# Products through the chunk inverses: tiles of 64 rows by 64 columns in place of 32 by 32

## The chip, the cores and the metric

One core of a Trainium2 chip runs the whole program. The metric is the device time of one execution in microseconds (us); the kernel before is given by the median of three runs and by one profiled execution. The engines are TensorE (PE; its weight loads are listed apart as PEld), VectorE (DVE), ScalarE (ACT), GpSimd (POOL), and SyncE (SP), which only issues transfers.

## The reference

The input x has 8 batches of 1024 tokens with 256 numbers each. A layer of gated delta attention with 16 heads of 16 numbers comes first, a layer of 8 experts after it; each is added to x through a layer norm.

```python
def step(S, inp):                       # one token; S is 16x16 for each batch and head
    q_t, k_t, v_t, a_t, b_t = inp
    Sk = jnp.einsum('bhij,bhj->bhi', S, k_t)
    a = a_t[..., None, None]
    b = b_t[..., None, None]
    S = a * (S - b * Sk[..., :, None] * k_t[..., None, :]) + b * v_t[..., :, None] * k_t[..., None, :]
    o = jnp.einsum('bhij,bhj->bhi', S, q_t)
    return (S, o)
...
x = x + _layernorm(_L0_attn_ref(_layernorm(x, axis=-1), ...), axis=-1)
x = x + _layernorm(_L0_ffn_ref(_layernorm(x, axis=-1), ...), axis=-1)
```

The attention first norms x, and projects q, k and v; q and k get length one. In the second layer every expert takes the 1024 tokens with the highest scores, norms them, and applies two matrices with a gelu between them. All numbers are float32.

## The kernel before

The program has three parts one behind the other: `attention`, `routing` (which tokens go to which expert) and `experts`. The change is in `attention`.

**Chunks and units.** The 1024 tokens are cut into NW = 8 windows of 128 tokens, a window into CW = 8 chunks of C = 16 tokens. A chunk of one half of the heads (8 heads, 128 partitions) of one batch is a unit; a window has UN = 2 x 8 x 8 = 128 units. In a chunk the recurrence over 16 tokens is a triangular system for each head; `inverses` works its inverse out on VectorE. The inverses are transposed by TensorE (`back`) into PSUM (`PP`), and from there copied into `T_bd`, which is the same memory as `K_bd`. `K_bd` is laid out as 128 partitions by [unit, m, 16]: for m = 0 the numbers of the even heads stand and those of the odd heads are zero, for m = 1 the other way round (a product with `parmask`). So the 32 partitions of two heads and the 32 adjacent numbers [m, 16] are a matrix with two blocks of 16x16.

**The products.** `through_inverse(w, c)` multiplies these for chunk c with two sets of 16 columns of `LPK`. It goes over the 16 units of the chunk, and `tiles` makes four matmuls of 32 rows by 32 columns out of each, one for every 32 partitions: 64 matmuls, each of which stands as two in the trace. `T_bd` is the weight side, the 32 columns of `LPK` move. ScalarE copies the results to `M1`. Chunk 0 has its own routine, `first_through_inverse`, at the end of the turn before; chunks 1 to 7 run in the turn of the window.

**The turn.** The engines run lists of instructions written out by hand, in `turn(w, ...)` of each engine's block; semaphores hold an engine until a count is reached. In turn w the recurrence of window w runs (chunk by chunk: `predictions`, VectorE's `values`, `changes`, VectorE's `states`), together with the output projection of window w - 1 (`out_project`), keys, queries and chunk products of window w + 1 (`keys_queries`, `sums_of_squares`, `chunk_product`, `inverses`, `back`) and norm, transposition and gates of window w + 2 (`first_norm` writes `XN`, `transpose_x`, `gates`). `XN` is a tile of its own, as is `xfT`, which holds the transposed output of the attention (`take_normed`) and then the scores of window w - 1 (`take_scores`), until SyncE has stored them.

**The copies.** `first_inverses` (ScalarE) copies chunk 0 of both halves of the rows, with two masks each. `other_inverses` copies chunks 1 to 7, ScalarE for the first eight rows t of each inverse and VectorE for the last eight, two masks each: 896 numbers in every partition, of which neighbours are written 128 bytes apart.

The line numbers in the rows are those of this kernel: L1059 is the matmul in `tiles`, L1064 the one-column matmul in `carry` that takes a wait, L1109 the gates, L1135 `keys_queries`, L1157 `sums_of_squares`, L1268 `out_project`, L1203 the transposes, L504 and L868 the copies in `other_inverses`.

Of the kernel before, what the change touches and what calls it, by code (L numbers as in the profile page):

```python
# [26 lines left out]
ACT = mybir.ActivationFunctionType  # L27
AX_X = mybir.AxisListType.X

P = 128  # L30
B, T, D = 8, 1024, 256
H, DH = 16, 16
C = 16
NW = T // P
CW = P // C
HALF = 2
HG = H // HALF
KD = D // P
COLS = B * P
UN = HALF * B * CW  # L40
# [45 lines left out]
def attention(nc, sem, x, wqkvT, wgT, bg, wbT, bb, woutT, gateT, x1_scr, xf_scr, z_scr, g_scr, ident, blkones):  # L86
# [5 lines left out]
    def sb(name, shape, dt=F32):  # L92
        return ctx.enter_context(nc.sbuf_tensor(name, shape, dt))

    with ctx:
# [10 lines left out]
        ones = sb("ones", [1, NC])  # L106
        bdmask = sb("bdmask", [P, HG])
        parmask = sb("parmask", [P, 2])
        nparmask = sb("nparmask", [P, 2])
        delta = sb("delta", [P, C])  # L110
        causal = sb("causal", [P, C])
# [3 lines left out]
        half_ln = sb("half_ln", [P, 1])  # L115

        X = sb("X", [P, B, D])
        XN = sb("XN", [P, B, D])
        XF = sb("XF", [P, B, D])
        xnT = sb("xnT", [P, KD, COLS])  # L120

# [5 lines left out]
        LPK = sb("LPK", [P, UN, 3, C])  # L127

        XT = sb("XT", [P, HG, C, C])
        sub = sb("sub", [P, (C // 2 - 1) * (C // 2) * HG])  # L130
        xfT = sb("xfT", [P, KD, COLS])
        K_bd = sb("K_bd", [P, UN, 2, C])
        K_rows = sb("K_rows", [P, UN // NQ, 2, C])
        cgS = sb("cgS", [P, UN])
        eKP = sb("eKP", [P, UN])
# [15 lines left out]
        flat = lambda t: t[:].rearrange("p a b c -> p (a b c)")  # L151
        SQ = flat(XT)[:, 0:COLS]
        RS = flat(K_rows)
        zsb = xfT[0:E, 0, :]
        T_bd = K_bd
        O = XF[:].rearrange("p b d -> p (b d)").rearrange("p (f n) -> p f n", f=HALF)
        VT = A[:].rearrange("p b d -> p (b d)").rearrange("p (f n) -> p f n", f=HALF)

# [3 lines left out]
        step_bank = lambda f, c: chain[2 * f + c % 2]  # L162
        ring = lambda n: PP[1][:, n % 2, :]
# [8 lines left out]
        s = {n: sem(n) for n in names}  # L172

        def wait(eng, name, n):
            if n > 0:
                eng.wait_ge(s[name], n)
# [4 lines left out]
        def fb(t):  # L181
            return t.rearrange({2: "p (g c) -> p g c", 3: "p (g c) t -> p g c t", 4: "p (g c) m t -> p g c m t"}[len(t.shape)],
                               c=CW)
# [10 lines left out]
        def pair(t):  # L194
            return t.rearrange("p m t -> p (m t)")

        def inverse_part(m, j, cs):

            return (fb(T_bd[:, :, m, 8 * j:8 * j + 8])[:, :, cs].rearrange("p g c t -> p t g c"),
                    PP[j][:].rearrange("p z (t g c) -> p (z t) g c", g=2 * B, c=CW)[:, :, :, cs])  # L200

        def halves(t):
            return t.rearrange("p (z n) -> p z n", z=2)
# [128 lines left out]
        def _(pool):  # L332
# [30 lines left out]
                nc.gpsimd.tensor_tensor(parmask[:], parmask[:], bdmask[:, h:h + 2], ALU.add).then_inc(s["i_par"], 1)  # L363
            pool.wait_ge(s["i_par"], 3)
            nc.gpsimd.tensor_scalar(nparmask[:], parmask[:], -1.0, 0.0, ALU.mult, ALU.add).then_inc(s["i_par"], 1)

            for h in range(HG):
                sel(out=delta[:], in_=delta[:], compare_op=ALU.not_equal, fill=1.0, base=-h * C, pattern=[[-1, C]],
# [68 lines left out]
        def _(act):  # L437
            act.preload_act_table_set("natural_log_exp_and_others")
            act.wait_ge(s["i_zero"], 9)
            act.wait_ge(s["i_par"], 4)  # L440

            def inv_std(k, v):

# [16 lines left out]
            def inverse_norms(v, j):  # L460
                wait(act, "ss_cl", v * 4 + j + 1)
                nc.scalar.activation(RS, RS, ACT.Ln, scale=NORM2_SCALE).then_inc(s["ss_ln"], 1)
                wait(act, "ss_ln", v * 4 + j + 1)
                nc.scalar.activation(RS, RS, ACT.Exp, scale=-0.5, bias=half_ln[:]).then_inc(s["rs_rdy"], 1)

# [24 lines left out]
            def first_inverses(v):  # L490

                wait(act, "kk_ps", v * 8 + 8)
                wait(act, "k_rows", v * NQ + 4)
                for j in range(2):
                    wait(act, "tb_ps", v * 2 + j + 1)
                    for m in range(2):
                        dst, src = inverse_part(m, j, slice(0, 1))
                        last = nc.scalar.activation(dst, src, ACT.Copy, scale=parmask[:, m:m + 1])
                last.then_inc(s["tq_sb"], 1)

            def other_inverses(v):
                for m in range(2):
                    dst, src = inverse_part(m, 0, slice(1, CW))
                    last = nc.scalar.activation(dst, src, ACT.Copy, scale=parmask[:, m:m + 1])  # L504
                last.then_inc(s["ta_sb"], 1)

            def take_output(w, c):
# [19 lines left out]
            def take_normed(p, i):  # L527
                if i == 0:
                    wait(act, "z_st", p * 16)
                wait(act, "xt_ps", p * 4 + i + 1)  # L530
                nc.scalar.activation(xfT[:, i // 2, i % 2 * 512:(i % 2 + 1) * 512], ring(i), ACT.Copy
                                     ).then_inc(s["xt_sb"], 1)
# [50 lines left out]
            def turn(w, prev, cur, nxt, nxt2):  # L583
                p, v, u = w - 1, w + 1, w + 2
                if cur:
                    other_inverses(w)
# [54 lines left out]
                if prev:  # L641
                    take_normed(p, 0)
# [6 lines left out]
                if prev:  # L649
                    take_normed(p, 1)  # L650
                    take_normed(p, 2)
                    take_normed(p, 3)
# [50 lines left out]
        def _(dve):  # L703
            tt, ts, stt = nc.vector.tensor_tensor, nc.vector.tensor_scalar, nc.vector.scalar_tensor_tensor
# [2 lines left out]
                nc.vector.memset(S_bd[:, f], 0.0).then_inc(s["s_bd"], 1)  # L707
            dve.wait_ge(s["i_diag"], 4)
            dve.wait_ge(s["i_late"], 1)
            dve.wait_ge(s["i_par"], 4)  # L710

            def moments(k, v, src):

# [9 lines left out]
            def normed(k, v, src, dst, rdy):  # L723

                wait(dve, f"n{k}", 2 * v + 2)
                for b in range(B):
                    last = ts(dst[:, b, :], src(b), mv[k][:, b, 0:1], rstd[k][:, b:b + 1], ALU.subtract, ALU.mult)  # L727
                last.then_inc(s[rdy], 1)
# [4 lines left out]

            def first_norm(u):
                wait(dve, "xnT_ps", u * 2)
                normed(0, u, lambda b: X[:, b, :], XN, "xn_rdy")

            def values(w, c):
# [29 lines left out]
            def clamp_squares(v, j):  # L768
# [3 lines left out]
                else:  # L772
                    wait(dve, "kq_n", v * 4 + j)
                ts(halves(RS), PP[0][:], NORM2_MIN, None, ALU.max).then_inc(s["ss_cl"], 1)  # L774

            def norm_kq(v, j):
                kq, f = ORDER[j]
                wait(dve, "rs_rdy", v * 4 + j + 1)
                tt(MV[v % 2][:, f, kq, :], MV[v % 2][:, f, kq, :], RS, ALU.mult).then_inc(s["kq_n"], 1)

# [80 lines left out]
            def other_inverses(v):  # L861

                wait(dve, "kk_ps", v * 8 + 8)
                wait(dve, "tb_ps", v * 2 + 2)
                wait(dve, "tq_sb", v + 1)
                for m in range(2):
                    dst, src = inverse_part(m, 1, slice(1, CW))
                    last = ts(dst, src, parmask[:, m:m + 1], None, ALU.mult)  # L868
                last.then_inc(s["td_sb"], 1)

            def cumulate(u):
# [31 lines left out]
            def turn(w, prev, cur, nxt, nxt2):  # L903
# [3 lines left out]
                if cur:  # L907
                    other_inverses(w)
                    values(w, 0)
                    states(w, 0)  # L910
# [56 lines left out]
                if nxt2:  # L967
                    first_norm(u)
# [83 lines left out]
        def _(pe):  # L1052
            mm = nc.tensor.matmul

            def tiles(out, lhsT, rhs):

                for q in range(NT):
                    r = slice(q * TILE, (q + 1) * TILE)
                    last = mm(out[r], lhsT[r], rhs[r], start=True, stop=True)  # L1059
                return last  # L1060

            def carry(spot):

                mm(spot, ident[:, 0:1], ident[:, 0:1], start=True, stop=True)  # L1064
# [112 lines left out]
            def first_through_inverse(v):  # L1177

                wait(pe, "tq_sb", v + 1)
                wait(pe, "kp_rdy", (v + 1) * NQ)  # L1180
                wait(pe, "ot_sb", v * 2 * CW)
                carry(step_bank(0, 1)[0:1, 0, 2, 0:1])
                for g in range(2 * B):
                    last = tiles(step_bank(g // B, 1)[:, g % B, 2:4, :], pair(T_bd[:, g * CW]), LPK[:, g * CW, 0:3:2])
                last.then_inc(s["t_ps"], 1)

            def through_inverse(v, c):

                if c == 1:
                    wait(pe, "ta_sb", v + 1)  # L1190
                    wait(pe, "td_sb", v + 1)
                if c >= 3:
                    wait(pe, "m1_rdy", v * CW + c - 1)
                carry(ring(c)[0:1, 0:1])
                for g in range(2 * B):
                    u = g * CW + c
                    last = tiles(ring(c)[:, g * 2 * C:(g + 1) * 2 * C], pair(T_bd[:, u]), LPK[:, u, 0:3:2])
                last.then_inc(s["t_ps"], 1)

            def four(out, src):  # L1200

                for t in range(4):
                    last = nc.tensor.transpose(out[:, t * P:(t + 1) * P], src(t), ident[:])  # L1203
                return last
# [20 lines left out]
            def transpose_x(u, k, z):  # L1225
                if z == 0:
# [3 lines left out]
                    else:  # L1230
                        wait(pe, "xnT_sb", u * 2 + 1)
                last = four(PP[0][:, z, :], lambda t: XN[:, 4 * z + t, k * P:(k + 1) * P])
                if z == 1:
# [39 lines left out]
            def turn(w, prev, cur, nxt, nxt2):  # L1273
# [18 lines left out]
                if cur:  # L1292
                    through_inverse(w, 1)
                if prev:
                    out_project(p, 1)
                if cur:
                    through_inverse(w, 2)
# [123 lines left out]
                if nxt:  # L1421
                    first_through_inverse(v)
# [534 lines left out]
```

## Time and profile before

| | us |
|---|---|
| median of 3 runs | 1965.96 |
| lowest and highest run | 1950.74, 1975.74 |
| the profiled execution, its own time | 1941.76 |
| its span, first to last instruction | 1940.0 |
| PE busy in the span | 1513.6 |
| DVE busy | 1127.2 |
| ACT busy | 627.2 |
| POOL busy | 458.0 |

The span is that of the profiled execution, and busy times are those of its instructions; where several instructions of an engine run at once the time counts once. The mean granted clock of TensorE was 0.844. "Idle before" is the time for which an engine did nothing ahead of an instruction, with what ended it; "issue" there means that the profile shows nothing that the engine waited for.

### The profile page before, as it was taken

The page shows a single profiled execution, that of the slowest core. Times are in us where ns is not written, and L with a number is a line of the kernel's source. Part 1 is how long each engine was busy: PE and PEld are TensorE (multiplying, and loading weights), DVE is VectorE, ACT ScalarE, POOL GpSimd, SP SyncE. Part 2 cuts the span into 40 slices and gives each one's busy share as a digit, 9 for nine tenths or more (in the row PEclk, how much of TensorE's full clock was granted, in tenths as well). Part 3 has the DMA queues.
Part 4 walks back from the last instruction along what each step waited for, and adds up shares of the span by engine and source line. Part 5 has one row for each costly group of instructions (what it writes and reads, how often), then busy time and mean ns, then how long its engine had stood idle before and what let it go on. Part 6 is the DMA issues. An engine that isn't in the chain of part 4 may idle for free. (4 is left out here: it accounts for less than half of the span.)

```text
span 1940.0 us, 80725 instructions
## 1 busy us (share of the span) xinstructions
PE 1513.6 (78%) x37666; PEld 1040.0 (54%) x37666; DVE 1127.2 (58%) x2679; ACT 627.2 (32%) x941; POOL 458.0 (24%) x400
## 2 busy tenths in 40 slices
PE   4767788787887788888888776743399999999960
PEld 2345565565565565565465455522266666666650
DVE  2573776875874785686685585546624354343226
ACT  1434234234233243334334323120222322223207
POOL 1110212212212212211121121110432333333227
PEclk9887868979878878889888787665599999999985
DMA  2120021121111111112111100142324443323138
GB/s 66 49 48 26 20 54 47 49 50 48 42 43 47 41 36 53 53 28 58 58 29 47 54 20 16 58 155 68 115 39 122 128 119 82 84 78 84 22 83 286
DMA packets 107579, 126.38 MB, mean 65 GB/s; under 512 B 23020, under 2 KB 98540, under 8 KB 107116
## 3 DMA queue, kind: packets, MB, share of 16 engines
q1 hardware_dynamic: 94956, 104.42, 17.8%
q0 software_dynamic: 12288, 16.79, 5.1%
q8 instruction: 296, 4.85, 1.0%
q14 instruction: 39, 0.32, 0.1%
HBM read 86.32 MB, written 43.25 MB: 67 GB/s over the span
## 5 line engine op out<-in xcount | busy, mean ns | idle before, releaser
L1931 PE MATMUL e_pO<-w,hT 128*128 128x256 f32 x1024 | 224.3, 380 | 6.2 <-ACT hT L1745 6.2
L1920 PE MATMUL e_pH<-yT,w 128*128 128x512 f32 x512 | 224.6, 597 | 0.9 <-ACT yT L1730 0.9
L1931 PEld LDWEIGHTS e_pO<-w,hT 128*128 128x128 f32 x1024 | 193.4, 190 | 38.5 <-ACT hT L1745 12.8
L1850 DVE TENSOR_TENSOR O<-e_pO,b 128x256 f32<-128x256 f32 x64 | 27.1, 423 | 274.1 <-PE e_pO L1931 274.1
L386 POOL TENSOR_TENSOR GST<-ST_bd,eGC 128x256 f32<-128x256 f32 x128 | 79.9, 631 | 405.1 <-DVE ST_bd L761 405.1
L1706 POOL DMA_INDIRECT acc_scr<-O,idx x64 | 110.9, 1733 | 214.7 <-DVE O L1852 210.4
L1920 PEld LDWEIGHTS e_pH<-yT,w 128*128 128x128 f32 x512 | 97.3, 191 | 118.0 <-issue 116.4
L1135 PE MATMUL pp<-xnT,w_sb 128*128 128x512 f32 x256 | 148.3, 721 | 8.4 <-DVE K_rows L774 5.8
L746 DVE SCALAR_TENSOR_TENSOR V2T<-chain,parmask,VT_bd 128x128 f32<-128x128 f32 x256 | 75.7, 336 | 132.1 <-PE chain L1059 131.4
L1059 PE MATMUL chain<-M,V_bd 32*32 32x32 f32 x8192 | 113.8, 205 | 34.2 <-issue 34.1
L1745 ACT ACTIVATE hT<-e_pH,b_sb 128x512 f32<-128x512 f32 x128 | 88.0, 687 | 159.6 <-PE e_pH L1920 159.6
L1059 PE MATMUL chain<-MV,S_bd 32*32 32x32 f32 x8192 | 118.6, 210 | 20.4 <-issue 19.8
L1059 PE MATMUL pp<-LPK,K_bd 32*32 32x32 f32 x7168 | 88.5, 202 | 50.2 <-issue 49.6
L1059 PE MATMUL pp<-MV,K_bd 32*32 32x32 f32 x8192 | 97.0, 200 | 36.3 <-issue 35.8
L394 POOL TENSOR_TENSOR K_rows<-K_rows 128x512 f32<-128x512 f32 x32 | 41.8, 1307 | 349.3 <-DVE K_rows L823 349.3
L1059 PEld LDWEIGHTS chain<-M,V_bd 32*32 32x32 f32 x8192 | 95.6, 117 | 39.5 <-issue 35.0
L761 DVE SCALAR_TENSOR_TENSOR ST_bd<-chain,parmask,GST 128x128 f32<-128x128 f32 x256 | 75.5, 335 | 70.9 <-PE chain L1059 65.5
L1059 PEld LDWEIGHTS chain<-MV,S_bd 32*32 32x32 f32 x8192 | 99.8, 121 | 28.3 <-issue 23.4
L403 POOL TENSOR_TENSOR A<-A,X 128x2048 f32<-128x2048 f32 x7 | 50.3, 7187 | 265.8 <-DVE A L727 265.8
L1059 PEld LDWEIGHTS pp<-LPK,K_bd 32*32 32x32 f32 x7168 | 77.2, 113 | 57.0 <-issue 54.7
L1059 PEld LDWEIGHTS pp<-MV,K_bd 32*32 32x32 f32 x8192 | 85.6, 112 | 41.1 <-issue 38.7
L511 ACT ACTIVATE MV<-chain 128x256 f32<-128x256 f32 x128 | 45.6, 382 | 145.1 <-DVE ST_bd L761 145.1
(213 smaller groups left out, 2651.9 us busy)
## 6 DMA issues: line engine op xcount, KB each, us to landing
X<-in_x SPq DMA_DIRECT2D x64, 256.0 KB, 2.9
R<-g_scr SPq DMA_DIRECT2D x16, 512.0 KB
RB<-g_scr SPq DMA_DIRECT2D x16, 512.0 KB
x_scr<-A SPq DMA_DIRECT2D x32, 256.0 KB, 2.5
xf_scr<-XF SPq DMA_DIRECT2D x32, 256.0 KB, 2.9
w<-in_fc1T SPq DMA_DIRECT2D x8, 1024.0 KB, 5.0
w<-in_fc2T SPq DMA_DIRECT2D x8, 1024.0 KB, 7.6
x_sb<-x_scr SPq DMA_DIRECT2D x8, 1024.0 KB, 12.9
```

The lines of the kernel that those rows point to most:

```text
L386: nc.gpsimd.tensor_tensor(GST[:, f].rearrange("p b m i -> p b (m i)"), ST_bd[:, f].rearrange("p b m i -> p b (m i)"), over_cols(fb(eGC[w % ...
L394: nc.gpsimd.tensor_tensor(K_rows[:, :, 0], K_rows[:, :, 0], K_rows[:, :, 1], ALU.add).then_inc(s["k_sum"], 1)
L403: nc.gpsimd.tensor_tensor(A[:], A[:], X[:], ALU.add).then_inc(s["x1_rdy"], 1)
L511: nc.scalar.activation(MV[w % 2][:, f].rearrange("p k (b c t) -> p b c k t", b=B, c=CW)[:, :, c], step_bank(f, c)[:, :, 0:3:2, :], ACT.Cop ...
L746: last = stt(V2T[:, f, :, m, :], step_bank(f, c)[:, :, 1, :], parmask[:, m:m + 1], fb(VT_bd[:, m])[:, f * B:(f + 1) * B, c, :], ALU.mult, ...
L761: last = stt(ST_bd[:, f, :, m, :], ps[:, :, 3, :], parmask[:, m:m + 1], GST[:, f, :, m, :], ALU.mult, ALU.add)
L1059: last = mm(out[r], lhsT[r], rhs[r], start=True, stop=True)
L1135: last = mm(PP[0][:, z, :], w_sb[:, k, kq * D + f * P:kq * D + (f + 1) * P], xnT[:, k, z * 512:(z + 1) * 512], start=k == 0, stop=k == KD - 1)
L1706: pool.indirect_dma_start(acc_scr[:, :], bass.IndirectOffsetOnAxis(ap=idx[e % 2][:, t:t + 1], axis=0), O[:, t, :], None, compute_op=ALU.ad ...
L1745: nc.scalar.activation(hT[:, c, z * 512:(z + 1) * 512], pH[n % NPH][:], ACT.Gelu_apprx_tanh, bias=b1_sb[:, e, c:c + 1]).then_inc(s["h_sb"], 1)
L1920: last = mm(pH[n % NPH][:], w1[i][:, k, c * P:(c + 1) * P], yT[i][:, k, z * 512:(z + 1) * 512], start=k == 0, stop=k == KD - 1)
L1931: last = mm(pO[n % 3][:, 0:D], hT[:, c, t * P:(t + 1) * P], w2[i][:, c, :], start=c == 0, stop=c == FC - 1)
```

## The change

`K_bd`, `XN` and `xfT` become parts of one tile, `shared`, of 128 partitions by 8192 numbers. Seen as [64, unit] it is `T_wide`: the row index n = m * 16 + t goes over four masks m, and the unit is innermost, so that neighbouring n stand 128 numbers apart. A new mask, `fourmask`, keeps every fourth head. The inverses of chunks 1 to 7 are copied with four masks instead of two, and each of their products takes two matmuls of 64 rows by 64 columns instead of four of 32 by 32. Chunk 0 keeps its tiles of 32 by 32 and two masks, in the new layout. Waits are added where the parts of the tile now hold one another up: the wide copies come after XN of the next window has been transposed and the scores of the window before last are stored, and XN and xfT are written after the products through the inverses.

```diff
-            return (fb(T_bd[:, :, m, 8 * j:8 * j + 8])[:, :, cs].rearrange("p g c t -> p t g c"),
+            return (T_wide[:, m * C + 8 * j:m * C + 8 * j + 8].rearrange("p t (g c) -> p t g c", c=CW)[:, :, :, cs],
                     PP[j][:].rearrange("p z (t g c) -> p (z t) g c", g=2 * B, c=CW)[:, :, :, cs])
+
+        def wide_inverse_part(m, j):
+
+            dst = T_wide[:, m * C + 8 * j:m * C + 8 * j + 8].rearrange("p t (g c) -> p t g c", c=CW)
+            return dst[:, :, :, 1:CW], inverse_part(0, j, slice(1, CW))[1]
...
+        K_bd = shared[:, 0].rearrange("p (u m t) -> p u m t", m=2, t=C)
+        XN = shared[:, 1, 0:B * D].rearrange("p (b d) -> p b d", b=B)
+        xfT = shared[:, 1, B * D:B * D + KD * COLS].rearrange("p (k n) -> p k n", k=KD)
...
-        T_bd = K_bd
+        T_wide = shared[:].rearrange("p z n -> p (z n)").rearrange("p (n u) -> p n u", u=UN)
...
+            nc.gpsimd.tensor_tensor(fourmask[:], bdmask[:, 0:4], bdmask[:, 4:8], ALU.add).then_inc(s["i_par"], 1)
...
             def other_inverses(v):
-                for m in range(2):
-                    dst, src = inverse_part(m, 0, slice(1, CW))
-                    last = nc.scalar.activation(dst, src, ACT.Copy, scale=parmask[:, m:m + 1])
+                wait(act, "xnT_ps", 2 * min(v + 2, NW))
+                wait(act, "z_st", 16 * (v - 1))
+                for m in range(4):
+                    dst, src = wide_inverse_part(m, 0)
+                    last = nc.scalar.activation(dst, src, ACT.Copy, scale=fourmask[:, m:m + 1])
...
             def take_normed(p, i):
                 if i == 0:
                     wait(act, "z_st", p * 16)
+                    wait(act, "t_ps", (p + 2) * CW)
...
             def first_norm(u):
                 wait(dve, "xnT_ps", u * 2)
+                wait(dve, "t_ps", (u - 1) * CW)
...
+                wait(dve, "xnT_ps", 2 * min(v + 2, NW))
+                wait(dve, "z_st", 16 * (v - 1))
-                for m in range(2):
-                    dst, src = inverse_part(m, 1, slice(1, CW))
-                    last = ts(dst, src, parmask[:, m:m + 1], None, ALU.mult)
+                for m in range(4):
+                    dst, src = wide_inverse_part(m, 1)
+                    last = ts(dst, src, fourmask[:, m:m + 1], None, ALU.mult)
...
-                    last = tiles(step_bank(g // B, 1)[:, g % B, 2:4, :], pair(T_bd[:, g * CW]), LPK[:, g * CW, 0:3:2])
+                    last = tiles(step_bank(g // B, 1)[:, g % B, 2:4, :], T_wide[:, 0:2 * C, g * CW], LPK[:, g * CW, 0:3:2])
...
-                    last = tiles(ring(c)[:, g * 2 * C:(g + 1) * 2 * C], pair(T_bd[:, u]), LPK[:, u, 0:3:2])
+                    for q in range(2):
+                        r = slice(q * P // 2, (q + 1) * P // 2)
+                        last = mm(ring(c)[r, g * 2 * C:(g + 1) * 2 * C], T_wide[r, :, u], LPK[r, u, 0:3:2],
+                                  start=True, stop=True)
```

On TensorE no group changes its place. This is the stretch of turn 1 from the first product through the inverses to the first part of `keys_queries`, before the change (out<-in, then partitions x columns, and the count):

```order
L1064 MATMUL pp<-ident 1x1
L1059 MATMUL pp<-LPK,K_bd 32x32 x64
L1268 MATMUL chain<-wout_sb,XF 128x256 x4
L1064 MATMUL pp<-ident 1x1
L1059 MATMUL pp<-LPK,K_bd 32x32 x64
L1268 MATMUL chain<-wout_sb,XF 128x256 x4
```

And the same stretch after it:

```order
L1078 MATMUL pp<-ident 1x1
L1213 MATMUL pp<-LPK,shared 64x32 x32
L1285 MATMUL chain<-wout_sb,XF 128x256 x4
L1078 MATMUL pp<-ident 1x1
L1213 MATMUL pp<-LPK,shared 64x32 x32
L1285 MATMUL chain<-wout_sb,XF 128x256 x4
```

Each group of 64 tiles has become one of 32. On VectorE the copies at the start of a turn stand between the sum of the outputs (L859) and the first `values` (L746, L750); before:

```order
L859 TENSOR_TENSOR XF<-MV 128x16x16
L868 TENSOR_SCALAR K_bd<-pp,parmask 128x8x16x7 x2
L746 SCALAR_TENSOR_TENSOR V2T<-chain,parmask,VT_bd 128x8x16 x2
L750 STREAM_TRANSPOSE V_bd<-V2T 128x256
L746 SCALAR_TENSOR_TENSOR V2T<-chain,parmask,VT_bd 128x8x16 x2
```

And after:

```order
L871 TENSOR_TENSOR XF<-MV 128x16x16
L882 TENSOR_SCALAR shared<-pp,fourmask 128x128x7 x4
L758 SCALAR_TENSOR_TENSOR V2T<-chain,parmask,VT_bd 128x8x16 x2
L762 STREAM_TRANSPOSE V_bd<-V2T 128x256
L758 SCALAR_TENSOR_TENSOR V2T<-chain,parmask,VT_bd 128x8x16 x2
```

Four copies stand where two did; nothing else has moved.

## Rows read from the trace of the kernel before

**Rows 1.** Sums by stretch: third of eight stages and all (start:end, length, busy).

```profile
433.40:464.00 30.60, 24.96 (x1147) 18.31 (x1146) 18.85 (x45) 12.94 (x21) 8.82 (x3) 0.99 0.11 28
...
sum 263.60, PE 204.80 PEld 150.06 DVE 141.68 ACT 95.69 POOL 60.03; mean PE 25.60 PEld 18.76 DVE 17.71 ACT 11.96 POOL 7.50
```

**Rows 2.** All waits of TensorE in 433 to 464 us (total, times, longest).

```profile
PE pp L1059 <- issue: 3.3, 4, 1.9
PE chain L1059 <- issue: 1.7, 1, 1.7
PE chain L1064 <- issue: 0.5, 1, 0.5
```

**Rows 3.** Order of time, TensorE, third stage (start, length, then idle before).

```profile
433.56 1.29 PE L1059 MATMUL pp<-LPK,K_bd 32*32 32x32 f32 x128
434.78 1.99 PE L1268 MATMUL chain<-wout_sb,XF 128*128 128x256 f32 x8
...
444.26 0.25 PE L1059 MATMUL chain<-MV,S_bd 32*32 32x32 f32 x5 [1.71 <-issue]
...
446.49 1.15 PE L1059 MATMUL pp<-LPK,K_bd 32*32 32x32 f32 x113
448.28 0.32 PE L1059 MATMUL pp<-LPK,K_bd 32*32 32x32 f32 x15 [0.64 <-issue]
...
450.57 1.10 PE L1059 MATMUL pp<-LPK,K_bd 32*32 32x32 f32 x107
452.02 0.38 PE L1059 MATMUL pp<-LPK,K_bd 32*32 32x32 f32 x21 [0.36 <-issue]
```

**Rows 4.** The queue that carries instructions, whole span (packets, MB, share).

```profile
q8 instruction: 296, 4.85, 1.0%
```

**Rows 5.** Groups by line and shape (busy, mean ns, idle before).

```profile
L1059 PE MATMUL pp<-LPK,K_bd 32*32 32x32 f32 x7168 | 88.5, 202 | 50.2 <-issue 49.6
L1059 PEld LDWEIGHTS pp<-LPK,K_bd 32*32 32x32 f32 x7168 | 77.2, 113 | 57.0 <-issue 54.7
...
L774 DVE TENSOR_SCALAR K_rows<-pp 128x1024 f32<-128x1024 f32 x32 | 39.1, 1223 | 52.2 <-PE pp L1157 52.0
...
L504 ACT ACTIVATE K_bd<-pp,parmask 128x896 f32<-128x896 f32 x16 | 26.5, 1764 | 0.0
L868 DVE TENSOR_SCALAR K_bd<-pp,parmask 128x896 f32<-128x896 f32 x16 | 26.2, 1716 | 0.7 <-ACT K_bd L498 0.7
...
L1059 PE MATMUL chain<-LPK,K_bd 32*32 32x32 f32 x1024 | 14.3, 221 | 3.6 <-issue 3.6
```

**Rows 6.** Order of time: one half of a window's gate products.

```profile
536.80 3.60 PEld L1109 LDWEIGHTS pp<-wab,xnT 128*64 128x64 f32 x32 [1.61 <-issue]
```

**Rows 7.** The gates' line by stretch (length, PE, PEld, granted clock, DMA share, GB/s).

```profile
536.80:540.40 3.60, 3.60 (x32) 3.60 (x32) 0.50 0.00 0
989.10:992.70 3.60, 3.57 (x32) 3.57 (x32) 0.98 0.02 5
```

**Rows 8.** Line of the transposes, weight loads (ns: least, median, most).

```profile
L1203 PEld LDWEIGHTS pp<-ident,XN x128: 137/141/231, 18.9 to 983.8; 128*128 128x128 f32 x128
...
L1203 PEld LDWEIGHTS pp<-ident,LPK x128: 185/196/230, 101.8 to 1132.1; 128*128 128x128 f32 x128
```

**Rows 9.** Order of time, TensorE: an output projection of the fourth stage.

```profile
589.62 3.75 PE L1268 MATMUL chain<-wout_sb,XF 128*128 128x256 f32 x8
```

**Rows 10.** Sums by stretch, two output projections (granted clock is third from the end).

```profile
434.80:436.60 1.80, 1.80 (x14) 1.42 (x8) 1.80 (x1) 1.76 (x2) 0.00 (x0) 1.00 0.48 116
589.60:593.20 3.60, 3.60 (x15) 2.52 (x8) 0.00 (x0) 0.00 (x0) 0.00 (x0) 0.50 0.00 0
```

**Rows 11.** Order of time, behind the copies of the fourth turn.

```profile
572.48 0.45 DVE L750 STREAM_TRANSPOSE V_bd<-V2T 128x256 f32<-128x256 f32 x1
...
579.27 1.02 ACT L453 ACTIVATE MV<-pp 128x1024 f32<-128x1024 f32 x1 [5.06 <-PE pp L1135]
579.28 0.75 PE L1059 MATMUL chain<-M,V_bd 32*32 32x32 f32 x64
```

More of the change, by code:

```diff
@@ L108, in attention @@
         parmask = sb("parmask", [P, 2])
+        fourmask = sb("fourmask", [P, 4])
         nparmask = sb("nparmask", [P, 2])
@@ L117, in attention @@
         X = sb("X", [P, B, D])
-        XN = sb("XN", [P, B, D])
         XF = sb("XF", [P, B, D])
@@ L130, in attention @@
         sub = sb("sub", [P, (C // 2 - 1) * (C // 2) * HG])
-        xfT = sb("xfT", [P, KD, COLS])
-        K_bd = sb("K_bd", [P, UN, 2, C])
+        shared = sb("shared", [P, 2, UN * 2 * C])
         K_rows = sb("K_rows", [P, UN // NQ, 2, C])
@@ L439, in _ @@
             act.wait_ge(s["i_zero"], 9)
-            act.wait_ge(s["i_par"], 4)
+            act.wait_ge(s["i_par"], 5)
             def inv_std(k, v):
@@ L709, in _ @@
             dve.wait_ge(s["i_late"], 1)
-            dve.wait_ge(s["i_par"], 4)
+            dve.wait_ge(s["i_par"], 5)
             def moments(k, v, src):
```

## The prediction

> **What bounds the kernel now.** I read the attention stage, since the change touches nothing behind it. One turn of it handles one window of 128 tokens, and the products through the inverses stand in one stage of each turn, from the first of seven blocks (`through_inverse(w, 1)`) to the last. Summed over the eight turns these stages take 263.6 us, and TensorE is busy for 204.8 of them [rows 1]. In the third stage TensorE waits for no other engine at all: its idle time is booked to "issue" alone [rows 2]. So TensorE is the bound there, and what a block of these products costs is paid in full.
>
> The order of time shows two prices for a block of 64 tiles (128 matmuls in the trace). Undisturbed it takes 1.29 us [rows 3]. The last matmul takes some 0.19 of that (their mean is 202 ns [rows 5]), so (1.29 - 0.19) / 127 = 8.7 ns from one to the next. In other blocks a pause cuts it: at 444.26, 448.28 and 452.02 us TensorE starts again after idle time that nothing explains but issue, and between these points lie 5 + 8 + 2 + 113 and 15 + 4 + 2 + 107 matmuls with the two that carry each wait, 128 both times, 4.02 and 3.74 us apart [rows 3]. A matmul is two instructions, a weight load and a product, so a pause comes after every 256. The queue that carries instructions moved 296 packets with 4.85 MB, some 16 KB each, enough for 256 instructions of 64 bytes [rows 4]. I read the pauses as TensorE waiting for its next packet of instructions, which it asks for only when the last one has begun. The dense 32x32 blocks run through a packet in about 1.2 us, and it takes some 3.7 us for the next to come. Over all 56 blocks 88.5 us are busy and 50.2 us such idle time, 138.7 together [rows 5], 2.48 us for one. Of the other 124.9 us in the stages, 8.6 are idle (58.8 idle in all, less 50.2).
>
> **The change part by part.** *The matmuls.* A block has 64 matmuls in the trace instead of 128, so half the instructions, each a tile of 64 rows by 64 columns. That takes the pressure from the packets. What it adds is in the weights: 64 columns, and one column stands 128 numbers (512 bytes) behind the other, since the unit is now innermost in T_wide. No 64x64 tile runs before, but one group comes close: the gates' products (L1109), with 64 weight columns 64 bytes apart and 32 moving columns, the same as here but over 128 rows. There 32 weight loads take 3.60 us [rows 6], 112 ns each; the last one's end counts in full, so I take 110. This is the same at a granted clock of 0.50 (1.2 GHz) and at 0.98, nearly all of it at 2.4 GHz [rows 7], while eight products of 256 columns take 3.75 us at the one and 1.99 at the other [rows 3, 9, 10]. So the pace comes from fetching the weights, not from the array. That spacing costs something is seen in the transposes too: a load of 128 adjacent columns (XN) has a median of 141 ns, of 128 columns 192 bytes apart (LPK) 196 ns [rows 8]. I take 110 ns for a load of 64 columns at 512 bytes, too.
>
> Two tiles stand beside each other, rows 0 to 63 and 64 to 127. Loads of different row groups overlap now: one 32x32 load takes 113 ns in the mean [rows 5], with 8.7 ns to the next. I assume the same for two, so 55 ns for a matmul. A block then takes 64 x 0.055 + 0.19 = 3.71 us, 56 take 207.8. Against 138.7 this is **+69 us**. Two such blocks hold a packet's worth of instructions and take 7.4 us, twice the 3.7 that a packet needs, so the pauses vanish; the 69 us have that in them. Of the 8.6 idle us in other lines of the stage I count half as gained, **-4** (ends 0 and -8.6).
>
> The Trainium skill (SBUF — State Buffer, in "Door 1: The DMA port swizzle") says that SBUF is read in lines of 16 bytes and that each access to a new line pays a penalty; here every column lies in a line of its own. By that rule rival B below has no chance and the forecast has its share too. The trace agrees in the medians, 141 and 196 ns, but not in the longest loads, 231 and 230 ns [rows 8], which are alike, so B keeps its chance.
>
> *The first block of a window* (c = 0) stays in 32x32 tiles, with spaced weights: a load of 32 columns at half of 110 is 55 ns on each of four tiles, 13.8 ns for a matmul. Now 128 of them take 14.3 / 8 = 1.79 us [rows 5], then 128 x 0.0138 + 0.19 = 1.95: **+1** in eight turns.
>
> *The clock.* The other work of a stage is out_project, keys_queries and sums_of_squares, groups that take 1.99 us at a granted clock of 1.00 and 3.75 at 0.50 [rows 3, 9, 10], 1.76 more. There are 6 of them in six turns and 3 in the first and last, 42. Whether the clock stays up between the slow blocks the trace doesn't show; the gates were met at either level [rows 7]. The ends are 0 and 42 x 1.76 = 74 us; I take a third, **+24**.
>
> *The copies.* Four masked copies of 896 numbers replace two, on ScalarE and on VectorE. One takes 1764 and 1716 ns now, with writes 128 bytes apart [rows 5], so two take 3.5 and 3.4 us. With the unit innermost both sides run in pieces of seven; a VectorE read of 1024 adjacent numbers takes 1223 ns [rows 5], so 1.07 us for 896, 4.3 for four: 0.9 us more, and at most 3.5 if a copy gets no faster. It costs nothing: the next VectorE product is wanted by TensorE at 579.28 us and was ready by 572.48 + 0.45 = 572.9, and ScalarE is idle for 5.06 us behind its copies until keys_queries is through [rows 11]. Without that cover it would be 8 x 0.9 = 7 us.
>
> *The new waits.* XN of the next window must be transposed and the scores of the window before last stored ahead of the wide copies. Both belong to the turn before: XN is transposed in its middle, and the wide copies are the first thing of the next. ScalarE's queue behind them holds the copies for keys_queries, VectorE's the first `values`; no one comes to wait. The waits in take_normed and first_norm are for products that end earlier in the same turn. The extra mask is one small GpSimd operation at the start. Nothing for all of these.
>
> Sum: 69 - 4 + 1 + 24 = **+90 us**. The profiled execution took 1941.76 us (span 1940.0), so 2032; the median of the three runs is 1965.96 and the change as forecast gives about **2055**.
>
> **The rivals.** *B, no price for the spacing* at 64 rows: a tile now loads 32 columns every 4 x 8.7 = 35 ns, so 64 in 70, with two tiles 35 ns for a matmul, 64 x 0.035 + 0.19 = 2.43 us a block, 136 in all. With the idle 4 to 9 gained: 1966 - 3 - 7 = 1956. For it: 128 spaced columns load in 196 ns, so the gates' 110 for 64 may be something of theirs. Against: their pace doesn't move with the clock.
>
> *C, the number of instructions decides* (the other side): a matmul costs 8.7 ns whatever its tile, a block 64 x 0.0087 + 0.19 = 0.75 us. Then the packets are the floor: the third stage has 1147 matmuls [rows 1], 896 of them these; 448 + 251 = 699 are 5.5 packets of 128 at 3.74 us, 20.4 us a stage, 163 in all, 100 less than 263.6: 1866. It decides if a load of 64 columns takes under 2 x 8.7 = 17 ns. For it: half the instructions in a stage that visibly waits for them. Against: 110 ns.
>
> The Trainium skill (TensorEngine Tiling (Array Packing), "Instruction Overhead") gives each matmul about 60 cycles of overhead, whatever is streamed. By that rule fewer, larger tiles gain, and C is its result here. At 2.4 GHz 60 cycles are 25 ns; the 8.7 ns between matmuls fit that only if tiles overlap it.
>
> *D, the two loads do not overlap*: 110 ns for every matmul, 64 x 0.110 + 0.19 = 7.23 us a block, 405 in all, +266, and with the clock's 40 or so 2270. Against: four tiles overlap today.
>
> **How the numbers follow.** The forecast A gets 0.72, B 0.12, C 0.08, D 0.08. A runs from 1966 + 69 - 9 = 2026 to 1966 + 69 + 1 + 74 = 2110. The range of 1940 to 2120 holds A and B, about 8 in 10. Under 2% a measurement of this kernel hardly tells a change from none (its runs spread from 1950.74 to 1975.74). Faster by more than that is C and a little of B, 0.09; within it the rest of B, and loads a good deal under 110 ns, 0.15; slower 0.76.
>
> **What would show it.** Right: the 64-row matmuls in groups of 64 with about 3.7 us each, their weight loads 110 ns apart on a tile whatever the clock, hardly any idle time booked to issue in these groups, stages near 41 us instead of 31 in the middle turns. B shows in groups of 2.4 us, C in groups under 1 us that are still cut by pauses, D in 7 us. The four copies should take about 4 us on either engine with no one waiting for them. I am wrong if a load of 64 rows is fetched at another pace than one of 128, or if the slow blocks hide under a wait that the stage has anyway, which [rows 2] speaks against.

## The result and the profile after

The changed kernel takes 2036.4 us in the median of four runs (2030.67 to 2046.37). The kernel before took 1967.97 beside it (1950.74 to 1975.74). The ratio is 1.0395, with a 95% interval of 1.0348 to 1.0442: slower. The profiled execution of the changed kernel took 2046.37 us (span 2044.5) at a mean granted clock of 0.818.

The groups by line and shape are where to look first (busy us, mean ns of one, then idle time before them and what ended it). L1213 is the new 64-row product, L1149 `keys_queries`, L1285 `out_project`, L1171 `sums_of_squares`, L882 and L514 the copies; they answer to [rows 5].

```profile
L1213 PE MATMUL pp<-LPK,shared 64*64 64x32 f32 x3584 | 210.9, 282 | 2.5 <-issue 2.5
L1213 PEld LDWEIGHTS pp<-LPK,shared 64*64 64x64 f32 x3584 | 203.7, 201 | 4.5 <-issue 2.6
...
L1149 PE MATMUL pp<-xnT,w_sb 128*128 128x512 f32 x256 | 166.0, 795 | 9.4 <-DVE K_rows L786 6.8 <-issue 1.4 <-ACT G L568 1.2
...
L1285 PE MATMUL chain<-wout_sb,XF 128*128 128x256 f32 x256 | 91.6, 522 | 1.6 <-DVE XF L871 1.6
...
L1171 PE MATMUL pp<-XT,blkones 128*128 128x512 f32 x128 | 76.9, 731 | 9.9 <-ACT XT L466 9.9
...
L882 DVE TENSOR_SCALAR shared<-pp,fourmask 128x896 f32<-128x896 f32 x32 | 34.5, 1136 | 0.8 <-ACT shared L506 0.8
...
L514 ACT ACTIVATE shared<-pp,fourmask 128x896 f32<-128x896 f32 x32 | 29.6, 1024 | 0.0
...
L1073 PE MATMUL chain<-LPK,shared 32*32 32x32 f32 x1024 | 17.1, 233 | 3.6 <-issue 3.6
```

The products through the inverses took 88.5 us with 50.2 of idle time, 138.7 together. They now take 210.9 with 2.5, 213.4 together: 74.7 more. The pauses are gone, and more than their length has come in loads. In the order of time, TensorE, the blocks stand without a cut, all but one of the 56; the first four rows are the third stage, as in [rows 3], the last two the fifth.

```profile
457.54 3.75 PE L1213 MATMUL pp<-LPK,shared 64*64 64x32 f32 x64
461.22 1.99 PE L1285 MATMUL chain<-wout_sb,XF 128*128 128x256 f32 x8
463.14 0.19 PE L1078 MATMUL pp<-ident 128*1 128x1 f32 x2
463.26 3.75 PE L1213 MATMUL pp<-LPK,shared 64*64 64x32 f32 x64
...
801.68 3.77 PE L1213 MATMUL pp<-LPK,shared 64*64 64x32 f32 x64
805.38 3.78 PE L1285 MATMUL chain<-wout_sb,XF 128*128 128x256 f32 x8
```

A block takes 3.75 us. Less 0.28 for its last matmul that is 63 steps of 55 ns. The granted clock is 1.00 under the first of these blocks (stretch 457.6 to 461.2). Under the last it is 0.50 (801.7 to 805.4), the lower level of 1.2 GHz, and the output projection behind it takes 3.78 us instead of 1.99; the block still takes 3.77. In the records the weight loads of a block begin in pairs, one for each row group, some 7 ns apart, with 110 ns from one pair to the next.

The sums by stretch answer to [rows 1]: the second, third and fifth of the eight stages and all of them (start:end, length, busy time of PE, PEld, DVE, ACT and POOL, granted clock, DMA share, GB/s).

```profile
294.50:340.60 46.10, 46.10 (x699) 37.68 (x698) 20.46 (x57) 13.15 (x21) 9.44 (x4) 0.80 0.17 48
457.40:500.90 43.50, 43.50 (x699) 35.68 (x698) 20.46 (x57) 13.15 (x21) 9.43 (x4) 0.87 0.15 44
...
794.00:843.50 49.50, 49.50 (x700) 38.28 (x699) 20.46 (x57) 13.15 (x22) 9.43 (x4) 0.67 0.11 34
...
sum 359.50, PE 356.97 PEld 290.62 DVE 147.43 ACT 95.90 POOL 63.59; mean PE 44.62 PEld 36.33 DVE 18.43 ACT 11.99 POOL 7.95
```

The stages have grown from 263.6 to 359.5 us, by 95.9. Of these 74.7 are the blocks. The other 21.2 are 29.8 of longer work in other lines (busy 204.8 - 88.5 = 116.3 before, 356.97 - 210.9 = 146.1 now) less the 8.6 of idle time that those lines had. TensorE was idle for 58.8 us of the stages, and is for 2.5. The rest of the span has grown by 8.6, from 1676.4 to 1685.0; 2.8 of it is the first blocks, in L1073's row.

The longer work is that of the unchanged products. These are the rows of the kernel before for the same three lines (same columns):

```profile
L1135 PE MATMUL pp<-xnT,w_sb 128*128 128x512 f32 x256 | 148.3, 721 | 8.4 <-DVE K_rows L774 5.8 <-issue 1.4 <-ACT G L557 1.2
...
L1268 PE MATMUL chain<-wout_sb,XF 128*128 128x256 f32 x256 | 78.9, 462 | 4.6 <-issue 2.9 <-DVE XF L859 1.6
...
L1157 PE MATMUL pp<-XT,blkones 128*128 128x512 f32 x128 | 73.8, 705 | 10.2 <-ACT XT L458 10.2
```

The same number of matmuls took 301.0 us and takes 334.5: 33.5 more, 30.9 of it in the stages (94.1 to 125.0), since the upper level of the clock is granted less often.

The queue that carries instructions answers to [rows 4]:

```profile
q8 instruction: 268, 4.39, 0.9%
```

That is 28 packets fewer. The span has 73605 instructions instead of 80725, and 7120 / 256 = 27.8. The packets' own records bear out that the pauses were waits for instructions. In the kernel before 35 pauses ahead of these products make up 49.7 us. In every one of them TensorE starts again 1.2 to 1.8 us after such a packet has landed, and the next packet begins 1.0 us or more after that start.

### The profile page after: what moved, and what is told of

It reads as the page before. It is cut to its first block and busy times, and to the rows that moved or that the text cites. A ratio compares the mean times of both kernels' runs of the same rounds, so it can differ in the third digit from the quotient of the medians.

```text
span 2044.5 us, 73605 instructions
## 1 busy us (share of the span) xinstructions
PE 1674.5 (82%) x34082; PEld 1186.7 (58%) x34082; DVE 1135.4 (56%) x2695; ACT 631.2 (31%) x957; POOL 458.0 (22%) x401
## 5 line engine op out<-in xcount | busy, mean ns | idle before, releaser
L1213 PE MATMUL pp<-LPK,shared 64*64 64x32 f32 x3584 | 210.9, 282 | 2.5 <-issue 2.5
L1213 PEld LDWEIGHTS pp<-LPK,shared 64*64 64x64 f32 x3584 | 203.7, 201 | 4.5 <-issue 2.6
L1149 PE MATMUL pp<-xnT,w_sb 128*128 128x512 f32 x256 | 166.0, 795 | 9.4 <-DVE K_rows L786 6.8
L1073 PE MATMUL chain<-M,V_bd 32*32 32x32 f32 x8192 | 116.0, 208 | 40.8 <-issue 40.3
L1073 PE MATMUL pp<-MV,shared 32*32 32x32 f32 x8192 | 98.9, 202 | 38.5 <-issue 38.3
L1073 PE MATMUL chain<-MV,S_bd 32*32 32x32 f32 x8192 | 117.0, 209 | 14.0 <-issue 13.5
L1073 PEld LDWEIGHTS chain<-M,V_bd 32*32 32x32 f32 x8192 | 97.5, 119 | 50.5 <-issue 46.1
L1073 PEld LDWEIGHTS pp<-MV,shared 32*32 32x32 f32 x8192 | 87.3, 113 | 44.9 <-issue 42.3
L1073 PEld LDWEIGHTS chain<-MV,S_bd 32*32 32x32 f32 x8192 | 98.4, 120 | 21.7 <-issue 17.4
L1149 PEld LDWEIGHTS pp<-xnT,w_sb 128*128 128x128 f32 x256 | 59.4, 250 | 73.9 <-issue 61.8
```

The lines of the kernel that those rows point to most:

```text
L1149: last = mm(PP[0][:, z, :], w_sb[:, k, kq * D + f * P:kq * D + (f + 1) * P], xnT[:, k, z * 512:(z + 1) * 512], start=k == 0, stop=k == KD - 1)
L1213: last = mm(ring(c)[r, g * 2 * C:(g + 1) * 2 * C], T_wide[r, :, u], LPK[r, u, 0:3:2], start=True, stop=True)
```

## The experiments

The theory, S in the expectations, is that the spacing of the weight columns sets the price of a load. Its rival, W, is that a load of 64 columns for 64 rows takes 110 ns wherever they lie. The first four kernels ran beside the kernel before at 1956.66 us (13 runs), the last two at 1954.74 (17 runs). All line numbers below are those of the kernel in question.

**e1_adjacent.** The changed kernel with the 64 columns of a unit next to one another; chunk 0 lies apart, its 32 columns next to one another, too.

```diff
-        T_wide = shared[:].rearrange("p z n -> p (z n)").rearrange("p (n u) -> p n u", u=UN)
+        T_all = shared[:].rearrange("p z n -> p (z n)")
+        T_first = T_all[:, 0:2 * B * 2 * C].rearrange("p (g n) -> p n g", n=2 * C)
+        T_rest = T_all[:, 1024:1024 + 2 * B * (CW - 1) * 4 * C]
+        T_wide = T_rest.rearrange("p (u n) -> p n u", n=4 * C)
...
```

> Keeps the 64x64 tiles, but lays the 64 weight columns of a unit side by side in memory (chunk 0 in a corner of its own, with 32 adjacent columns). The copies then write numbers 256 bytes apart again, four on each engine at some 1.7 us. Theory S (the spacing of the columns is the price): a load of 64 takes no more than 2 x 35 = 70 ns, so a block at most 64 x 0.035 + 0.19 = 2.4 us in place of 3.77; 56 blocks give back at least 75 us and the clock in the stages rises, so 1930 to 1975 us. Rival W (a load of 64 columns takes 110 ns however they lie, since the gates' loads and those of the change have 64 both): blocks stay at 3.77 us and the time at 2036 or above. If the copies, now 7 us on either engine, are not covered, up to 8 x 3.5 = 28 us come on top in both.

Measured: 1925.54 us (1912.11 to 1931.85, 4 runs), ratio 0.9859 (0.9791 to 0.9927). Its groups by line and shape:

```profile
L1152 PE MATMUL pp<-xnT,w_sb 128*128 128x512 f32 x256 | 137.1, 673 | 18.0 <-issue 9.3 <-DVE K_rows L789 7.1 <-ACT G L571 1.2
L1216 PE MATMUL pp<-LPK,shared 64*64 64x32 f32 x3584 | 121.5, 224 | 4.4 <-issue 4.4
...
L885 DVE TENSOR_SCALAR shared<-pp,fourmask 128x896 f32<-128x896 f32 x32 | 51.2, 1715 | 0.8 <-ACT shared L509 0.8
L517 ACT ACTIVATE shared<-pp,fourmask 128x896 f32<-128x896 f32 x32 | 51.0, 1767 | 0.0
```

And two of its blocks in the order of time, TensorE:

```profile
433.46 2.06 PE L1216 MATMUL pp<-LPK,shared 64*64 64x32 f32 x64
...
586.47 3.63 PE L1216 MATMUL pp<-LPK,shared 64*64 64x32 f32 x64
```

S holds and W falls: the same 3584 matmuls take 125.9 us instead of 213.4 when nothing but the layout differs. A step is (2.06 - 0.22) / 63 = 29 ns in the first of the two blocks. In the second the granted clock is 0.50 (stretch 586.3 to 589.9), and a step is (3.63 - 0.29) / 63 = 53 ns. So a load of adjacent columns follows the clock, as the array does, and one of spaced columns doesn't. The time is 4 us below what S wanted at the least (1930), since the 70 ns a load in that sum were an upper bound: a step is 29 ns and not 35. This kernel is faster than the kernel before, too; the pauses for instructions have gone there without a slower load to pay for it. What the 9.3 us of "issue" at L1152 are, the fifth experiment shows.

**e2_small_spaced.** The layout of the change, with the 32x32 tiles and the two masks of before.

```diff
-                for m in range(4):
+                for m in range(2):
...
-                    for q in range(2):
-                        r = slice(q * P // 2, (q + 1) * P // 2)
-                        last = mm(ring(c)[r, g * 2 * C:(g + 1) * 2 * C], T_wide[r, :, u], LPK[r, u, 0:3:2],
-                                  start=True, stop=True)
+                    last = tiles(ring(c)[:, g * 2 * C:(g + 1) * 2 * C], T_wide[:, 0:2 * C, u], LPK[:, u, 0:3:2])
```

> Goes back to tiles of 32x32 (128 matmuls a block) and two masks, in the layout of the change with the unit innermost. Theory S: a load of 32 spaced columns takes 55 ns on each of four tiles, 13.8 ns from one matmul to the next, an undisturbed block 128 x 0.0138 + 0.19 = 1.95 us in place of 1.29. If TensorE waits for a packet of instructions every 128 matmuls, some 3.7 us apart, most of that hides in the pauses: 1968 to 1985 us. If the pauses are something that does not shrink when the blocks grow, 56 x 0.66 = 37 us are added: 2005. Rival W: no price for spacing, blocks of 1.29 and 1968.

Measured: 1962.15 us (10 runs), ratio 1.0035 (0.9999 to 1.0072). The group by line and shape:

```profile
L1073 PE MATMUL pp<-LPK,shared 32*32 32x32 f32 x7168 | 121.5, 222 | 34.4 <-issue 34.4
```

The spacing costs here as well: the products are busy for 121.5 us instead of 88.5 [rows 5], and an undisturbed block takes 2.05 us (at 444.53) where 1.95 was expected and 1.29 stood before. But 15.8 of these 33.0 come out of the pauses, which shrink from 50.2 to 34.4. The block is slower and the next packet of instructions comes no later, so there is less to wait for. The sum is 17.2 us more in these rows, and the interval of the ratio allows 0 to 14; ahead of `keys_queries` and `out_project` there are 5.8 us less of idle time (5.6 and 1.6, where the kernel before has 8.4 and 4.6). The expected times were reckoned from 1968 us for the kernel before, which here took 1956.66. The 0 to 17 us that were expected on top fit; the 37 us without any hiding don't.

**e3_spaced28 and e4_spaced8.** Two other spacings of the same 64 columns: 28 bytes from one to the next, each in a line of 16 bytes of its own, and 8 bytes, two in a line. The second needs eight copies of 448 numbers in place of four of 896. The edits are shown against e1_adjacent.

```diff
-        T_wide = T_rest.rearrange("p (u n) -> p n u", n=4 * C)
+        T_wide = T_rest.rearrange("p (g n c) -> p n g c", n=4 * C, c=CW - 1)
...
```

```diff
-        T_wide = T_rest.rearrange("p (u n) -> p n u", n=4 * C)
+        T_wide = T_rest.rearrange("p (b c n a) -> p n b c a", c=CW - 1, n=4 * C, a=2)
...
```

> As the change, but the columns of a unit lie 28 bytes apart (seven chunks innermost) in place of 512; the copies still write pieces of seven adjacent numbers, so they stay at 1.0 and 1.1 us. If any spacing beyond one line of 16 bytes costs the same (theory S as the gates show it at 64 bytes): blocks of 3.77 us, 2036. If the distance matters (512 bytes being dearer than 28): shorter blocks, and a time between 1950 and 2036. Rival W: 2036 as well, so this run tells only within S.

> As the change, but the columns of a unit lie 8 bytes apart (two batches interleaved), two in every 16 bytes; eight copies of 448 numbers on each engine, some 0.9 us each. If a line of 16 bytes read twice in a row is as good as adjacent numbers (the page SBUF - State Buffer of the Trainium skill has it so): blocks as short as with adjacent columns, at most 2.4 us, and 1930 to 1975. If only adjacent numbers are fast: blocks of 3.77 us and 2036 or, with the longer copies, up to 2065. In between, 2.4 to 3.7 us, if the price is paid by the line and halves with two columns in each.

Measured: 2049.46 us for 28 bytes (2045.65 to 2054.07, 4 runs), ratio 1.0516 (1.0459 to 1.0574), and 1932.76 for 8 bytes (1922.15 to 1940.83, 4 runs), ratio 0.9892 (0.9829 to 0.9955). The groups by line and shape, first of 28 bytes:

```profile
L1215 PE MATMUL pp<-LPK,shared 64*64 64x32 f32 x3584 | 220.9, 288 | 2.3 <-issue 2.3
...
L1151 PE MATMUL pp<-xnT,w_sb 128*128 128x512 f32 x256 | 168.8, 807 | 7.4 <-DVE K_rows L788 4.0 <-issue 2.2 <-ACT G L570 1.2
```

Then of 8 bytes:

```profile
L1154 PE MATMUL pp<-xnT,w_sb 128*128 128x512 f32 x256 | 140.3, 686 | 18.1 <-issue 10.0 <-DVE K_rows L790 6.4 <-ACT G L572 1.2
L1218 PE MATMUL pp<-LPK,shared 64*64 64x32 f32 x3584 | 127.1, 229 | 4.2 <-issue 4.2
```

28 bytes cost no less than 512 (220.9 against 210.9 us), and 8 bytes cost nearly as little as adjacent columns (127.1 against 121.5). The price has a step somewhere between 8 and 28 bytes, and isn't in proportion to the distance. The Trainium skill (SBUF — State Buffer, the remark on cachelines in "Door 1: The DMA port swizzle") has lines of 16 bytes, of which each should be hit twice or more. These two runs agree. The clock goes with the pace of the loads: `keys_queries` takes 807 ns a matmul at 28 bytes and 686 at 8, the span's mean granted clock is 0.818 and 0.845.

**e5_copies_twice.** The kernel before, with each pair of copies in `other_inverses` made twice on either engine.

```diff
-                for m in range(2):
-                    dst, src = inverse_part(m, 0, slice(1, CW))
-                    last = nc.scalar.activation(dst, src, ACT.Copy, scale=parmask[:, m:m + 1])
-                last.then_inc(s["ta_sb"], 1)
+                for z in range(2):
+                    wait(act, "ta_sb", 2 * v + z)
+                    for m in range(2):
+                        dst, src = inverse_part(m, 0, slice(1, CW))
+                        last = nc.scalar.activation(dst, src, ACT.Copy, scale=parmask[:, m:m + 1])
+                    last.then_inc(s["ta_sb"], 1)
...
```

> The kernel before, with 32 by 32 tiles, whose copies of the triangular product are each made twice, on ScalarE and on VectorE. The prediction costs copies at nothing, since both engines stand idle there before TensorE's next step asks for them. By that the time stays the kernel before's, ratio 0.997 to 1.005. The rival, that the copies are on TensorE's path, wants about 3.5 us more in each of the 8 turns, some 27 us, ratio 1.010 to 1.018.

Measured: 1962.3 us (12 runs), ratio 1.005 (1.0023 to 1.0076). The ratio stands between the two forecasts, at the upper end of the first. Its interval shuts out no change at all and the rival's 1.010: the copies cost something, and less than 27 us. The order of time in the first turn shows where it comes from, here of the kernel before (ScalarE's copies, then the first part of `keys_queries`):

```profile
129.62 3.32 ACT L504 ACTIVATE K_bd<-pp,parmask 128x896 f32<-128x896 f32 x2
...
133.04 5.05 PE L1135 MATMUL pp<-xnT,w_sb 128*128 128x512 f32 x8 [1.07 <-issue]
```

And of the kernel with doubled copies:

```profile
134.23 6.64 ACT L506 ACTIVATE K_bd<-pp,parmask 128x896 f32<-128x896 f32 x4
...
140.97 6.08 PE L1139 MATMUL pp<-xnT,w_sb 128*128 128x512 f32 x8 [4.01 <-issue]
```

The copies end at 132.94 and 140.87 us, and `keys_queries` starts 0.10 behind them both times. `keys_queries` writes into the bank that ScalarE's copies read, so it holds `wait(pe, "ta_sb", v)`. The profile books this wait to "issue", though it is one for ScalarE. In its group the idle time booked to issue goes from 1.4 to 5.8 us:

```profile
L1139 PE MATMUL pp<-xnT,w_sb 128*128 128x512 f32 x256 | 152.5, 738 | 13.8 <-DVE K_rows L776 6.7 <-issue 5.8 <-ACT G L559 1.2
```

In the six other turns that have this step the copies of the kernel before end 1.3 to 4.5 us ahead of it, so most of the added 3.3 us a turn is covered. With the doubled copies `keys_queries` starts 0.10 us behind them in four of the seven turns instead of one. The ratio stands for some 10 us. Between the two profiles 4.4 us are this wait and 4.2 the longer busy time of the same line; the rest of the 16.5 us between the two spans isn't placed.

**e6_rows_last.** e1_adjacent, with the copies' loops turned: the eight row numbers are innermost.

```diff
-            dst = T_wide[:, m * C + 8 * j:m * C + 8 * j + 8].rearrange("p t (g c) -> p t g c", c=CW - 1)
-            return dst, PP[j][:].rearrange("p z (t g c) -> p (z t) g c", g=2 * B, c=CW)[:, :, :, 1:CW]
+            dst = T_wide[:, m * C + 8 * j:m * C + 8 * j + 8].rearrange("p t (g c) -> p g c t", c=CW - 1)
+            return dst, PP[j][:].rearrange("p z (t g c) -> p g c (z t)", g=2 * B, c=CW)[:, :, 1:CW]
```

> The 64 by 64 tiles with adjacent columns (e1_adjacent: 1925.54 us, its copies 1767 and 1715 ns where the change's take 1024 and 1136 ns), whose copies now walk the eight row numbers innermost, so that they write pieces of 8 numbers in a row and read PSUM with a stride. If it is the spacing of the writes that made those copies longer, one takes 1.0 to 1.2 us now; if reading PSUM with a stride costs as much, 1.7 us or more. By the theory that copies are covered the time stays at e1_adjacent's either way, ratio 0.979 to 0.993; if they were on the path there, shorter ones give back up to 20 us, ratio 0.970 to 0.978.

Measured: 1915.42 us (1895.93 to 1918.72, 6 runs), ratio 0.976 (0.9714 to 0.9806), the fastest of all. Its groups by line and shape:

```profile
L1152 PE MATMUL pp<-xnT,w_sb 128*128 128x512 f32 x256 | 135.9, 668 | 7.4 <-DVE K_rows L789 4.4 <-issue 1.5 <-ACT G L571 1.2
...
L885 DVE TENSOR_SCALAR shared<-pp,fourmask 128x896 f32<-128x896 f32 x32 | 34.5, 1135 | 0.8 <-ACT shared L509 0.8
...
L517 ACT ACTIVATE shared<-pp,fourmask 128x896 f32<-128x896 f32 x32 | 29.7, 1024 | 0.0
```

The copies fall to 1024 and 1135 ns, so the spacing of the writes had made those of e1_adjacent longer, and reading PSUM with a stride costs nothing that shows. The wait of `keys_queries` falls from 9.3 to 1.5 us with them, beside 7.9 us between the two spans (1924.9 and 1917.0). With the copies of e1_adjacent `keys_queries` starts 0.10 us behind them in six of seven turns, with these in the first alone, where 1.15 us of waiting are left. So four copies of 1.77 us were on the path in most turns, and four of 1.02 are in one. The expected ratio for that was 0.970 to 0.978. The intervals of the two ratios overlap; the gain over e1_adjacent rests on the two profiles.

## Why the prediction came out right

Its direction and its main mechanism hold, and the time lies in its range; the cover that it gave for the copies was wrong. Step by step:

- **TensorE is the bound, and a block is paid in full.** Right: idle time in the stages went from 58.8 to 2.5 us and all else is price.
- **The block.** 110 ns for a load was read off a line with 128 rows, and is what 64 rows take, at either clock level. Two tiles overlap, as assumed: their loads begin 7 ns apart. The row given for the overlap didn't show it, since 113 ns for a 32x32 load is more than the 4 x 8.7 = 35 ns in which a tile gets its next one. The sum was 69 us and is 74.7: the blocks are busy for 210.9 us instead of 207.8, and 2.5 us of pauses remain. The last matmul of a block takes 0.28 us and not 0.19, which is 5.0 us more in 56 blocks; a block has 63 steps and not 64, which takes 3.1 of that back.
- **The spacing is the cause.** e1, e3 and e4 show it: 125.9, 223.2 and 131.3 us, idle time included, for the same matmuls in the same places.
- **Other idle time, -4, and the clock, +24.** In the stages they were -8.6 and +29.8, together 21.2 against 20. The first lies at the end of its range. The second was a choice, a third of the way between its ends, and that it came so near is in part luck. The reason for it holds: between the slow blocks the clock stays up in some stages (0.87 in the third) and not in others (0.67 in the fifth). The middle stages take 43.5 to 49.5 us, where some 41 were to be the sign.
- **The first block, +1.** It was 2.8: (17.1 / 8 - 0.23) / 127 = 15.0 ns a matmul, where 13.8 was set.
- **Copies.** 3.7 and 4.3 us a turn (29.6 / 8 and 34.5 / 8), 4.3 forecast. They cost about nothing, but the reason given was wrong. The prediction took ScalarE's idle time behind its copies as their cover, and overlooked that `keys_queries`, which ends this idle time, waits for these copies itself. In the first turn they were on the path already, with 1.07 us, and are now with 1.35. A copy that had got no faster would have cost as it does in e1_adjacent, by an estimate from its rows some 8 us.
- **New waits, nothing.** Right: the copies' own rows show 0.0 and 0.8 us of idle time ahead of them, where 0.0 and 0.7 stood before.
- **The rest of the span.** Taken as unchanged, it grew by 8.6 us; 2.8 are the first blocks, and 33.5 - 30.9 = 2.6 of `keys_queries`, `out_project` and `sums_of_squares` lie outside the stages. The last 3 aren't placed.
- **From the profile to the median.** The terms give 104.5 us between the two profiled executions where 90 were forecast. But 68 lie between the medians, which is why 2055 was too high and not too low. The profiled execution of before (1941.76) was below every run that the median of 1967.97 is taken from, and that of after (2046.37) is the slowest of its four. The prediction added the sum to the median as if the two stood alike. That its sum was 14 us too small brought 2055 nearer to the time, by luck. What makes one execution of the kernel before take 1939 us and another 1976 stays open; the term that differs most between these profiles is the clock, 33.5 us, and part of it may belong to the execution and not to the change.

Of the rivals, B (no price for the spacing, blocks of 2.4 us) falls, though its 2.43 us is near the 2.06 of adjacent columns. C (the count of instructions decides) falls for spaced columns, and e1 shows where it is half right: the halved count does remove the pauses, yet a matmul of adjacent columns still takes 29 ns and not 8.7. D (no overlap, 7.2 us) falls.

## What to carry to other kernels

When a tile is made larger to save instructions, look at what its weight load will read: the columns of one tile have to lie next to one another, or at least two in 16 bytes, or the load can cost more than the instructions saved, as it did here. Put the price of the layout on the copy that writes it, and let that copy write in short runs, since a strided read of PSUM cost nothing here. Before an engine's idle time is called cover, look at what the step that ends it waits for; the profile may book such a wait to "issue".

## What the hardware showed beyond expectation

Spaced loads take the same at both clock levels, 55 ns a matmul, and adjacent ones 29 at 2.4 GHz and 53 at 1.2: at the lower level spacing costs next to nothing. 28 bytes are a little dearer than 512, (3.92 - 0.28) / 63 = 58 ns against 55, for which no run here gives a reason.

TensorE was busy without a gap in the second stages of both the changed kernel and e1_adjacent, and was granted 0.80 in the one (above) and 1.00 in the other, as the sum by stretch of e1_adjacent shows (columns as above):

```profile
287.00:315.80 28.80, 28.80 (x699) 22.84 (x698) 18.28 (x44) 13.15 (x21) 8.82 (x3) 1.00 0.10 27
```

The two kernels with 64 columns in lines of their own have a mean granted clock of 0.818 each over the span; those with adjacent columns or two in a line have 0.853, 0.849 and 0.845, and the kernel before 0.844. Over all runs the two lie at 0.811 to 0.825, the three at 0.843 to 0.860, and the kernel before at 0.824 to 0.844. That slow loads bring the lower clock is the reading of these five; nothing was run that changes the one without the other.

The dense 32x32 matmuls of the kernel before wait for their own instructions. The Trainium skill (Runtime: NRT & Kernel Launch, "Instruction fetch mechanics") describes blocks of 256 instructions, each fetched while the one before it runs, and thereby mostly hidden. The count agrees (28 packets fewer for 7120 instructions fewer); the hiding doesn't hold for these blocks, which stood idle for 50.2 us, and for 34.4 when their loads were slower.
